# Loading the down-projection weights one slab at a time instead of two at a time

### What is the reference?

```python
x = x + _L0_attn_a_ref(_layernorm(x), ...)
x = x + _L0_ffn_ref(_layernorm(x), w_gate, w_up, w_down)
x = x + _L0_attn_b_ref(_layernorm(x), W)
x = x + _L0_ffn_ref(_layernorm(x), w_gate, w_up, w_down)

# _L0_ffn_ref: hidden width 3072, integer weights times 1/127
gate = jnp.einsum('bsd,hd->bsh', x, wg)
up = jnp.einsum('bsd,hd->bsh', x, wu)
h = jax.nn.silu(gate) * up
return jnp.einsum('bsh,dh->bsd', h, wd)
```

### What was edited?

Every slab is now loaded by a transfer of its own, of 256 KB, into its own half of the buffer. It waits for the matmuls of the slab before last, which used the same half (`w` already holds `wd_cons[hi - 2]`, or `prev_wd_cons[slot]` for the first two). Even slabs are issued by SyncE with the semaphore `sd_wc`, odd ones by ScalarE with `sd_w4`.

```diff
                     wdsem = sd_wc if slot == 0 else sd_w4
                     wdq = "sync" if slot == 0 else "scalar"
                     if first and c == 0:
...
-                    elif slot == 0:
+                    else:
                         if first:
                             w += mk_cache_all
-                        if hi >= 2:
-                            w.append(wd_cons[hi - 1])
-                        else:
-                            w.append(prev_wd_cons[1])
-                        srcp = bass.AP(wd_c, hi * P * 1024,
-                                       [[1024, P], [P * 1024, 2], [1, 1024]])
-                        mk_wd[hi] = dma("sync" if (hi // 2) % 2 == 0 else "scalar",
-                                        wd_pair[:], srcp, wdsem, wait=w)
-                    else:
-                        mk_wd[hi] = mk_wd[hi - 1]
+                        mk_wd[hi] = dma(wdq, wd_sb[slot][:],
+                                        wd_c[hi * P:(hi + 1) * P, :], wdsem,
+                                        wait=w)
```

### What did one profiled run look like?

One profiled execution on the slowest core, in us unless ns is written; L12 is line 12 of the kernel. 1 busy time (PEld: TensorE's weight loads), 2 busy tenths in 40 slices (PEclk: granted clock), 3 DMA queues, 4 the chain that ended last, 5 costly groups with the idle time before them and its releaser, 6 DMA issues.

```text
span 3795.2 us, 29558 instructions; the slowest of 8 cores (3733.2 to 3795.2 us)
## 1 busy us (share of the span) xinstructions
PE 2168.3 (57%) x9275; PEld 1023.5 (27%) x9432; DVE 955.8 (25%) x1617; ACT 776.5 (20%) x1196; POOL 323.6 (9%) x404
## 2 busy tenths in 40 slices
PE   0455555455555037486665962296758567575585
PEld 0233333233332013132221421142323223232231
DVE  3244444444444101120110203433222011021110
ACT  0354454454452330020110101000012001010010
POOL 0222222222222001200000000000000000000000
PEclk9677666767666569696786965597879778687696
DMA  7100000000000752401102014402131110111101
GB/s 234 61 1 23 23 1 23 23 1 23 23 1 26 233 193 89 153 12 50 50 34 78 1 50 144 161 1 86 59 131 70 44 56 23 51 39 50 61 17 66
DMA packets 68504, 233.28 MB, mean 61 GB/s; under 512 B 7106, under 2 KB 7234, under 8 KB 66308
## 3 DMA queue, kind: packets, MB, share of 16 engines
q10 hardware_dynamic: 35040, 112.21, 8.3%
q1 hardware_dynamic: 26788, 91.92, 7.3%
q0 software_dynamic: 6528, 27.27, 1.8%
HBM read 170.55 MB, written 60.82 MB: 61 GB/s over the span
## 4 chain that ended last, share of the span: by engine, by line
PE 43%; DMA 20%; DVE 11%; ACT 9%; issue 7%; DVEq 4%; POOLq 2%; POOL 2%; ACTq 2%; SPq 0%
PE ps_s L976 13%; PE ps_s L1053 8%; DMA arena<-wd_c 7%; PE ps L1053 6%; PE ps_s L942 4%; DVEq L143 3%; DMA arena<-xs 3%; PE ps L1321 2%; POOLq L143 2%; ACT L679 2%; POOL arena L560 2%; DVE arena L516 2%; PE ps_s L1268 2%; PE ps L759 2%; PE ps_s L1231 1%
## 5 line engine op out<-in xcount | busy, mean ns | idle before, releaser
L1053 PE MATMUL ps_s<-arena 128*128 128x512 bf16 x752 | 329.8, 582 | 353.0 <-DMA arena<-wd_c 301.6
L976 PE MATMUL ps_s<-arena 128*128 128x512 bf16 x2256 | 508.8, 386 | 10.8 <-DVE arena L328 8.6
L584 PE MATMUL ps_s<-arena 128*128 128x256 bf16 x1024 | 208.9, 390 | 356.5 <-ACT arena L508 353.7
L318 PE MATMUL ps<-arena 128*128 128x128 bf16 x512 | 63.5, 307 | 482.9 <-DVE arena L307 482.9
L266 ACT ACTIVATE arena<-arena 128x1024 bf16<-128x1024 f32 x64 | 67.6, 1056 | 1239.1 <-DMA arena<-xs 1149.9
L976 PEld LDWEIGHTS ps_s<-arena 128*128 128x128 bf16 x2304 | 228.5, 99 | 289.7 <-issue 27.9
L1053 PE MATMUL ps<-arena 128*128 128x512 bf16 x752 | 284.4, 512 | 3.4 <-issue 3.3
L1069 DVE SCALAR_TENSOR_TENSOR arena<-ps_s,arena 128x512 f32<-128x512 f32 x32 | 19.9, 683 | 911.0 <-PE ps L1053 911.0
L584 PEld LDWEIGHTS ps_s<-arena 128*128 128x128 bf16 x1024 | 134.4, 135 | 424.2 <-issue 372.7
L942 PE MATMUL ps_s<-arena 128*128 128x512 bf16 x752 | 170.0, 387 | 124.9 <-ACT arena L952 64.0
L1053 PEld LDWEIGHTS ps_s<-arena 128*128 128x128 bf16 x768 | 92.6, 130 | 542.6 <-issue 533.6
(11 more groups left out here) (93 smaller groups left out, 2378.0 us busy)
## 6 DMA issues: line engine op xcount, KB each, us to landing
xs<-arena ACTq DMA_DIRECT2D x48, 512.0 KB, 2.9
arena<-xs ACTq DMA_DIRECT2D x48, 512.0 KB, 4.2
arena<-wd_c SPq DMA_DIRECT2D x42, 512.0 KB, 3.5
arena<-wd_c ACTq DMA_DIRECT2D x42, 512.0 KB, 3.7
arena<-wg_t SPq DMA_DIRECT2D x16, 768.0 KB, 6.4
arena<-wu_t SPq DMA_DIRECT2D x16, 768.0 KB, 6.7
arena<-x ACTq DMA_DIRECT2D x16, 512.0 KB, 4.1
arena<-w_in ACTq DMA_DIRECT2D x8, 1024.0 KB, 10.5
```

The lines of the kernel that those rows point to most:

```text
L318: lambda e, s=xn_bf_tile, dj=dj, pbf=pbf: e.transpose(pbf[:, dj * P:(dj + 1) * P], s[:, dj * P:(dj + 1) * P], g_ident),
L584: lambda e, dj=dj, ci=ci, bkx=bkx, half=half, par=par: e.matmul(psb[bkx][:, half * TCM:(half + 1) * TCM], win_bf[:, dj * 4096 + ci * P: dj ...
L976: lambda e, hi=hi, dj=dj, bk=bk, par=par, wsrc=wsrc: e.matmul(psb[bk], wsrc[:, dj * H + hi * P: dj * H + (hi + 1) * P], fxnt[par][:, dj * ...
L1053: lambda e, hi=hi, tt=tt, half=half, bk=bk, slot=slot: e.matmul(psb[bk], h_sb[:, hi * 512 + tt * P: hi * 512 + (tt + 1) * P], wd_sb[slot][ ...
```

### How long did it take before?

| what | value |
|---|---|
| median of 2 timed runs | 3844.23 us (3801.25 and 3887.21) |
| time of the profiled execution | 3796.75 us |
| its span on the slowest core (core 2) | 3795.2 us |
| TensorE matmuls, busy | 2168.3 us, 57% of the span |
| down projection L1053, busy | 329.8 us (banks in `ps_s`) + 284.4 us (the other banks) |
| L1053 idle before, for the transfer from `wd_c` | 301.6 us, 77 times |
| transfer from `wd_c` in the chain that ended last | 7% of the span |
| mean granted TensorE clock, 8 cores | 0.742 to 0.753 |

### What was predicted before the run?

Alternating transfer and matmuls in the down projection were taken to lie on the path setting the end. From 3801 us, 84 x (10.23 - 5.2) = 420 us less gives about 3380; predicted 3385 us, range 3320 to 3490.

### What happened to the run time?

Run time went down by 10.7%.

The changed kernel takes 3403.71 us (median of 11 runs, 3393.34 to 3585.69); the kernel before, timed beside it, takes 3816.19 us (10 runs, 3798.45 to 3956.61). The ratio is 0.893, with a 95% interval of 0.890 to 0.895: 409 us less (3816 x 0.107). The slowest core's span fell from 3795.2 to 3391.8 us. In some runs the cores of one die (half of the chip) get a lower clock, and the time is longer; the medians come from all runs, the ratio only from runs without this.

What follows compares the result with a forecast made beforehand.

Steps and rivals of the forecast that it cites:

- Transfer and TensorE take turns, 10.23 us a pair: Down projection, seven of eight chunks, kernel before: 3.66 us transfer, some 0.15 to start, about 6.4 of matmuls per slab pair.
- The half-size load takes 2.8 us, with 0.2 us around it: Down projection, changed kernel: one slab's 256 KB load estimated at 2.8 us plus 0.2, against 3.66 us for a pair's transfer.
- Two slabs in 4.7 us at full clock: Down projection: each buffer half reused every 3.0 + 1.7 = 4.7 us, two slabs passing; TensorE idles about 0.65 us per slab.
- The clock would be mostly full, 5.2 us a pair: Down projection: mostly full clock expected, as in the first chunk with gaps of about 1.8 us; 5.2 us per pair.
- The sum: Seven chunks' down projections: 84 pairs times (10.23 - 5.2) saves 420 us; 465 at full clock throughout, 288 at half clock.
- The way to end slower: Down projection: late loads, half issued by ScalarE, make 14.4 us per pair, some 4150 us; slower by over 2%: chance 0.01.

### Why was the prediction right?

**The outcome and its main cause.** 3385 us, in a range of 3320 to 3490, was predicted, and 3403.71 us was measured. In the kernel before, the two slabs' places were one unit: the load could start only when TensorE had finished both, so TensorE stood still for a whole 512 KB transfer in each pair of slabs. With two places that are reused one at a time, each load runs under the other slab's matmuls. The seven down projections concerned shrank from 810.4 to 415.3 us, which is 395 of the 403 us that the span lost. With the 512 KB transfers of the kernel before kept, and only a second pair of places added, the kernel took 3333.44 us, 0.874 of the time before. With the 256 KB transfers kept, but their overlap taken away, it took 3642.4 us, a ratio of 0.958. The changed kernel is at 0.893: it is the overlap, and not the size of the transfers, that brings most of it.

**Transfer and TensorE take turns, 10.23 us a pair.** The turns are as described, but 10.23 us was read from one pair and multiplied by all 84 (7 chunks of 12). Two things make that too much. The first pair of each of the seven stages was already there, since its load starts as soon as the stage before is done: TensorE idled 77 times for this weight and not 84. And from one pair to the next took 9.94 us on average, since early pairs of most stages ran partly or wholly at full clock. Over the whole stages it is 9.65 us a pair.

**The half-size load takes 2.8 us, with 0.2 us around it.** The forecast took this from stores that GpSimd issues to DRAM, 2.9 us for 256 KB and 3.9 for 512 KB. The measured medians of the loads are 2.5 us (issued by SyncE) and 2.6 us (by ScalarE), with a step of 0.14 us before the matmuls and some 0.06 us before the next issue. The Trainium skill, "DMA: Bandwidth & Descriptors", section "Anatomy of one DMA — SWDGE (gpsimd) path", gives a fixed 2.0 us plus the bytes at 436 GB/s, for transfers that GpSimd issues; an estimate by that page is 2.6 us for 256 KB and 3.2 us for 512 KB. The loads here, which SyncE and ScalarE issue, agree at 256 KB; at 512 KB they took 3.5 and 3.7 us, and GpSimd's own stores took the 2.9 and 3.9 us above. But for the 256 KB loads the measured times are longer than the estimate, and the measurement decides.

**Two slabs in 4.7 us at full clock.** The cycle was the right one: transfer, then one slab's matmuls, for each half of the buffer. In the changed kernel's chain it took 4.61 us. TensorE waited 87.2 us in all, about 0.5 us per slab, where 0.65 was forecast. The mean over all seven stages is 4.94 us per pair, since the first pair of most stages ran slowly and some loads landed later.

**The clock would be mostly full, 5.2 us a pair.** Right, and cautious. Within the stages the granted clock is 1.00; over whole stages it is 0.96 to 0.98, and 1.00 in the last. What is slow is the first pair: in the first of these stages TensorE had stood still 13.3 us, waiting for VectorE, shortly before it, and the pair began at half clock. The forecast leaned on one slab of the first chunk, which ran at full clock behind a wait of 1.8 us. That was thin: the chunk as a whole had a granted clock of 0.82, and some of its slabs, behind waits of 2.2 and 4.1 us for example, began at half clock.

In the kernel before, the granted clock was 0.66 to 0.72 over whole stages, and TensorE had stood still 3.6 us or more before each of the 77 pairs. That idleness was the reason: with the same transfers, waiting for the same things, but with matmuls by zero in the gaps, the real matmuls were busy 424.2 us instead of 614.2, and the kernel took 3611.49 us, 199 less. So of the 409 us gained, about half is the clock, and the other half (some 210 us) is time in which TensorE no longer stands still. The trace says much the same: in the seven stages TensorE was busy 503 us before and 325 after, and idle 307 us before and 90 after, so of the 395 us 177 are busy time and 218 idle time. (28 of these stages' matmuls have no record in the trace of the kernel before, so a few of the idle us were busy ones.) The Trainium skill, "TensorE: Matmul & The Clock Gate", section "HAM oscillation — how this bites in real kernels", describes this pattern, short bursts of matmuls between waits for a transfer with each burst starting cold. The trace of the kernel before agrees for the 69 of its 77 bursts behind a wait that began at half clock, and not for the eight that began at full clock.

**The sum.** 420 us were forecast, 409 measured. It is this close partly by luck, because two errors nearly cancel. Taking one pair's 10.23 us for all 84 is 84 x (10.23 - 9.65) = 49 us too many, 27 of them for the seven waits that were not there (7 x 3.9) and 22 for the other 77 pairs (77 x (10.23 - 9.94)). Taking 5.2 us for the 4.94 measured is 22 us too few. What remains is 84 x (9.65 - 4.94) = 396 us. The stretches between the stages gave another 8 us, and where the last 5 us come from is open.

**The way to end slower.** Loads issued by ScalarE, late behind its layer-norm work, would have cost 3.66 us per slab. They hardly came late: TensorE waited about 0.6 us on average for the odd slabs, which ScalarE issues, and about 0.4 us for the even ones, which SyncE issues. The longest of these waits was 2.4 us.

### What carries over to other kernels?

Two places filled by one transfer are not a double buffer: ask which matmuls must be done before a load may start, and which are left to cover it. Where TensorE stands still for a few microseconds in every turn, read the granted clock of that stretch too; here the slow clock cost about as much as the waits did. The same memory, reused one place at a time, got most of what doubling it got (ratio 0.893 against 0.874). And before one turn's time is multiplied by their number, compare it with the mean over the stage: here that alone was 49 us.

### What did the runs show that was not expected?

- A modest change in the waits moved the clock a lot, but the length of the wait does not alone settle how the next matmuls start. With one 256 KB transfer per slab but no overlap, TensorE's mean wait per pair fell only from 3.9 to 3.2 us, and yet 41 of 77 pairs started at full clock instead of 8. In that kernel pairs behind nearly equal waits (2.88 and 2.89 us) started at half clock and at full clock, and in the kernel before one pair ran wholly at full clock behind a wait of 3.70 us. What decides between them was not tried.
- Within the kernel without overlap, the stages of the first feed-forward block took 79 to 86 us, those of the second 98 to 104 us, with the same instructions. The median wait was 2.9 us in the first block and 3.4 us in the second, and the granted clock was 0.85 to 0.96 and 0.75 to 0.81. Why the same loads land later in the second block was not tried.
- Two 256 KB transfers started together land later than alternating ones: medians 3.0 and 3.2 us without the overlap, 2.5 and 2.6 us in the changed kernel.
- 1232 added matmuls by zero (77 gaps x 16) made the kernel before 5.2% faster.
